# Spare bf16 products on TensorE ahead of the turns in the norms of two expert stages

### What does this kernel compute?

```python
x = x + attn_a(layernorm(x), ...)        # gated recurrence over 256 steps, 16 heads
x = x + ffn(layernorm(x), ...)           # first expert stage
x = x + attn_b(layernorm(x), ...)        # softmax attention with relative positions
x = x + ffn(layernorm(x), ...)           # second expert stage

def ffn(x):                              # x is (8, 256, 128), float32
    xf = x.reshape(-1, 128)              # 2048 tokens
    geglu = lambda x, w1, w2, w3: gelu(x @ w1) * (x @ w2) @ w3      # 128 -> 512 -> 128
    shared = geglu(xf, w1s, w2s, w3s)
    idx = argmax(xf @ Wg, axis=-1)       # one of 8 experts for each token
    final = sum over e of where(idx == e, geglu(xf, W1[e], W2[e], W3[e]), 0)
    return shared + final
```

### What does the change do?

In both expert stages, ahead of the turns of chunks 0, 1 and 2, TensorE computes products of `cb`, which holds four 128 x 128 constant matrices in bf16, with its first matrix, the identity. Each has 512 columns and writes a PSUM bank that nothing reads at that time: bank 5 in the first stage, bank 3 in the second, which the turns of chunk 3 overwrite later. The counts are 7, 5 and 4 in the first stage and 14, 5 and 4 in the second, 39 in all. One wait ahead of them, for the constants' conversion to bf16, is met long before. Nothing is removed and nothing else is moved.

```diff
+                def spare_products(count):
+
+                    for _ in range(count):
+                        nc.tensor.matmul(PS[:, 5 if f == 0 else 3], cb[:, 0], cb[:].rearrange("p a k -> p (a k)"),
+                                         start=True, stop=True)
+
+                pe.wait_ge(consts_cast.sem, consts_cast.item(3))
                 for c in range(NC - 1):
+                    spare_products(((7, 14)[f], 5, 4)[c])
                     turn_tiles(l, c, lambda n: xn[:, n, 0:D])
                 pe.wait_ge(ffn_here.sem, ffn_here.moved(5 + NE))
```

### What does the profiler show before the change?

One profiled execution on the slowest core, in us unless ns is written; L12 is line 12 of the kernel. 1 busy time (PEld: TensorE's weight loads), 2 busy tenths in 40 slices (PEclk: granted clock), 3 DMA queues, 4 the chain that ended last, 5 costly groups with the idle time before them and its releaser, 6 DMA issues. The chain is left out here.

```text
span 576.3 us, 14177 instructions
## 1 busy us (share of the span) xinstructions
PE 502.0 (87%) x4474; PEld 374.0 (65%) x4475; DVE 375.6 (65%) x953; ACT 345.1 (60%) x721; POOL 178.7 (31%) x280
## 2 busy tenths in 40 slices
PE   2999747897999997676999999999996899799997
PEld 1422126454999984355777777777775456799994
DVE  4599967363344437794898998999984382344444
ACT  5411028522455535884899999999995723355531
POOL 0277730046133340265022222322221027033330
PEclk9999977799899999995899999999999799899999
DMA  8990000001311108266943234224000001311105
GB/s 288 361 178 0 0 2 1 1 29 47 53 41 41 38 10 180 87 209 224 320 138 96 74 113 134 62 77 137 2 2 2 1 18 52 49 44 43 41 11 146
DMA packets 79502, 48.27 MB, mean 84 GB/s; under 512 B 11284, under 2 KB 75722, under 8 KB 79460
## 3 DMA queue, kind: packets, MB, share of 16 engines
q1 hardware_dynamic: 76968, 43.58, 26.8%
q0 software_dynamic: 2496, 4.22, 2.3%
HBM read 32.11 MB, written 16.58 MB: 84 GB/s over the span
## 5 line engine op out<-in xcount | busy, mean ns | idle before, releaser
L1443 ACT ACTIVATE xT<-PS,nmax 128x256 f32<-128x256 f32 x256 | 103.2, 522 | 6.8 <-DVE nmax L1234 6.4
L1232 DVE TENSOR_REDUCE mxs<-PS 128x4 f32<-128x1024 f32 x64 | 78.4, 1224 | 2.2
L1518 POOL DMA_INDIRECT token_out<-arena,slot_ids x46 | 45.2, 983 | 101.9 <-DVE arena L1110 99.8
L1450 ACT COPY arena<-PS 128x512 f32<-128x512 f32 x128 | 72.8, 660 | 0.3 <-PE PS L806 0.2
L1377 ACT ACTIVATE arena<-PS 128x512 f32<-128x512 f32 x46 | 27.5, 597 | 74.2 <-PE PS L629 74.2
L806 PE MATMUL PS<-C,xT 128*128 128x128 f32 x512 | 69.3, 278 | 2.3 <-ACT arena L1450 1.4
L1117 DVE TENSOR_TENSOR arena<-arena,PS 128x512 f32<-128x512 f32 x46 | 31.6, 688 | 58.2 <-PE PS L636 53.2
L806 PEld LDWEIGHTS PS<-C,xT 128*128 128x128 f32 x512 | 57.2, 142 | 8.8 <-ACT arena L1450 3.6
L1512 POOL DMA_INDIRECT slot_rows<-xn,slotu x32 | 31.1, 971 | 82.7 <-DVE slotu L1065 73.6
L1229 DVE COPY_PREDICATED PS<-msk,PS 128x512 f32<-128x512 uint8 x64 | 44.4, 693 | 17.9 <-POOL nsd_now L1559 7.6
L1503 POOL TENSOR_TENSOR arena<-arena 128x512 f32<-128x512 f32 x32 | 40.4, 1267 | 38.1 <-DVE arena L954 34.4
(11 more groups left out here) (150 smaller groups left out, 887.5 us busy)
## 6 DMA issues: line engine op xcount, KB each, us to landing
arena<-query_parts SPq DMA_DIRECT2D x96, 128.0 KB
query_parts<-arena SPq DMA_DIRECT2D x12, 384.0 KB, 3.3
w<-w_dram SPq DMA_DIRECT2D x2, 2048.0 KB, 14.0
arena<-key_parts SPq DMA_DIRECT2D x24, 128.0 KB
slot_rows<-crow SPq DMA_DIRECT2D x2, 1483.5 KB, 11.6
arena<-slot_rows SPq DMA_DIRECT2D x46, 64.5 KB, 1.8
w3t<-w_dram SPq DMA_DIRECT2D x8, 256.0 KB, 6.3
arena<-token_out SPq DMA_DIRECT2D x8, 256.0 KB, 3.6
```

The source lines that it names most:

```text
L1232: nc.vector.tensor_reduce(mxs[:, k % 2], main, AX_X, ALU.max).then_inc(s_max.sem, 1)
L1443: nc.scalar.activation(pr[:, k % 2, a], main[:, a], ACT.Exp, scale=SCALE, bias=nmax[:, (k // HG) % 2, h:h + 1]).then_inc(s_exp.sem, 1)
L1450: nc.scalar.copy(prT[:, k % 2, 2 * a:2 * a + 2].rearrange("p a t -> p (a t)"), PS[:, 5 + a])\
L1518: pool.indirect_dma_start(token_out[:, :], bass.IndirectOffsetOnAxis(ap=slot_ids[:, s:s + 1], axis=0), er[:, s], None, bounds_check=TOK - ...
```

### How long did it take before?

| what | value |
|---|---|
| median of 3 runs | 582.44 us |
| lowest, highest | 578.22, 583.10 us |
| the profiled execution's own time | 578.09 us |
| its span | 576.3 us |
| TensorE products, busy | 502.0 us (87%) |
| VectorE, busy | 375.6 us (65%) |
| ScalarE, busy | 345.1 us (60%) |
| GpSimd, busy | 178.7 us (31%) |
| mean granted clock of TensorE, share of full speed | 0.951 |

### Faster or slower?

About level: a run takes 0.45% less time than it did.

With the change the kernel took 577.84 us (median of 20 runs, 577.15 to 579.69), against 581.16 us of the kernel before in as many runs (578.02 to 583.59). The ratio is 0.9955, 95% interval 0.994 to 0.9971; of 581.16 us that is 2.6 us, with 1.7 to 3.5 us by the interval. The two medians by themselves lie 3.3 us apart.

A forecast was written before the change was run, and what follows sets the result against it. It took the kernel to be bound there by a chain from ScalarE's normalising through TensorE's turns to the routing. Terms of 0.65, 0.40 and 0.15 us gave 1.2 us per stage, 2.4 in both: 582.4 - 2.4 = 580.0 us, range 576.3 to 582.8.

The forecast's parts named there:

- the idle wait itself is not to be won, but the clock at the norm's end is: Second-stage norm: not TensorE's idle 3.32 us but what then runs slowly at clock 0.50 can be won back.
- The two larger terms: End of the second norm: last turns start 0.65 us late behind a half-clock shared product, and take 1.06, not 0.66 us: 0.40.
- The third term: End of the norm: the router's last product, partly at half clock, adds perhaps 0.15 us more.
- the added work fits: TensorE's waits in the norms: fourteen products make 3.4 us against the idle 3.32; the smaller groups stay inside their waits.
- the gain reaches the end: Behind the norms, the stage waits for the routing, so both stages' 2.4 us should shorten the whole: 580.0 us.
- The way to end slower: Norm waits: clock falls anyway, products at 0.48 us overrun by 3.4 and 1.8 us: 587.6 us; slower by over 1%: 0.04.

### Why was the prediction right?

The main cause: TensorE's granted clock fell to 0.50 (1.2 GHz) while the norm's rows were being made, and the last turns and products, on which the routing waits, ran at that level. Spare products of 512 columns in those waits hold it at 1.00. Seven traces, of the two kernels and of five variants, hold fourteen norms. From the last chunk's statistics to the start of the routing the six norms with the products took 9.23 or 9.24 us; the eight norms without them, or with products of 16 columns, took 10.23 to 10.97 us. With the same number of products of 16 columns the kernel took 1.0006 of its time before (0.9984 to 1.0027), with those of 512 columns 0.9955 (0.994 to 0.9971). The clock rose in every execution and not only in the profiled one: its mean over the span was 0.963 to 0.967 in the twenty of the changed kernel, 0.943 to 0.954 in 42 of the kernel before, and 0.943 to 0.951 in ten with 16 columns.

Point by point:

- That the idle wait itself is not to be won, but the clock at the norm's end is: right. ScalarE normalises a chunk in 1.65 us before and after. TensorE's clock at the end of the second norm (450 to 452 us) went from 0.50 to 1.00.
- The two larger terms, 0.65 us for the last turns starting late and 0.40 us for their running slowly: right in size. In the second stage the delay behind the ready rows went from 0.65 to 0.05 us, as the shared product ahead of the turns took 1.02 instead of 1.91 us, and the turns went from 1.06 to 0.66 us.
- The third term, 0.15 us for the router's products: mis-sized. It depends on when the clock rises again. In the second stage of the two profiled kernels it was zero, 1.79 us both times; over all the traces the products took 1.79 to 2.53 us in norms without the full spare products and 1.79 us in every norm with them. So the gain of a norm was not 1.2 us each time but 1.0 to 1.7 us.
- That the added work fits: right. Fourteen products took 3.19 us, estimated at 3.4 us, and the turns after them still waited 0.30 us for their rows; after the groups of five and four the turns waited 0.44 and 0.69 us.
- That the gain reaches the end, because the routing is what the stage waits for: right in the sum, 2.6 us by the ratio against the forecast 2.4 us, but incomplete as a mechanism. The prediction let everything that the routing gains through to the end. In the two profiled executions the norms gained 1.25 and 1.00 us, and behind the routing, from the slot numbers to the stage's first sum of expert rows into `x`, the changed kernel took 1.43 us longer in the first stage (98.95 to 100.38) and 0.65 us longer in the second (98.64 to 99.29); the spans were 576.3 and 576.4 us. In the first stage this happened at the first expert tile, where TensorE idles about 4 us and then runs at the lower clock for a stretch of varying length: a lead of 1.37 us at that tile's turn was 0.16 us two turns later. In the second stage that lead went only from 0.46 to 0.29 us there, and where the rest of the 0.65 us went is open. With products in the wait for the first expert tile as well, the clock was 1.00 there, and the norms' products were still worth 2.15 us by the medians, 1.3 us by the ratios. In the one trace of each, about 2.2 of the 2.9 us that the norms gained was still there at the first sums into `x`. So the gain does not hang on the lower clock behind that wait.
- That the sum comes so close is in part luck. With the products the two norms together were shorter by 2.2 to 3.1 us, by the trace that they are compared with, and some of that was given back behind the routing, which the sum did not have.
- The time itself came out at 577.84 us, 2.2 us under the forecast 580.0 us and inside its range. The forecast started from 582.44 us, the median of three runs of the kernel before; over twenty runs that median is 581.16 us, which accounts for 1.3 us of it.
- The way to end slower, products that run at the lower clock and overrun their waits, did not come about: no window of these stretches shows less than 1.00.

The Trainium skill's page "TensorE: Matmul & The Clock Gate", Part 1, says that the throttled level is TensorE's default and activity releases it. The traces agree: 1.00 in all six norms with the products of 512 columns, 0.60 to 0.69 over the stretch in the others. The page adds that the moment of the change varies from run to run, because it is not tied to the kernel's start; the lengths of 10.23 to 10.97 us without the products, against 9.23 and 9.24 us with them, fit that.

What stays open: how much of the first norm's gain the first expert tile takes back on the average. From the slot numbers to the stage's first sum into `x` the first stage took 100.38 and 100.01 us in the two traces with products in the first norm and nothing at the first expert tile, and 98.95, 99.14 and 99.23 us in the three without. That points to a return of about 1 us. But in the second stage one trace without the full products took 100.69 us and two others 98.64 and 98.67 us, and the two with them took 99.29 and 98.64 us, so that stretch varies by itself, and few traces bear on it. With the products in the first norm alone the kernel took 1.0 us less, with an interval that reaches zero; with those in the second norm alone it took 2.2 us less, 0.9 to 3.5 us by the interval. How the gain divides between the two norms is not settled.

### What carries over to other kernels?

Where an engine chain ends in a few short TensorE products after a wait, compare their durations with the same products elsewhere and read the granted clock there: here 1.06 against 0.66 us for the last turns, and 1.91 against 1.02 us for the product ahead of them, told most of the gain beforehand. Fill such a wait with products that keep TensorE busy for about its length, on operands that are ready and a bank that nobody reads; as many products of 16 columns gained nothing here. Count only what runs slowly at the wait's end on the path, not the wait. Then look at the next long wait: in this kernel the wait for the first expert tile, filled alone, brought the kernel to 0.9949 of its time.

### What did the runs show of the hardware?

The lower level outlasts the wait ahead of it. After idle waits of about 4 us at the first expert tile TensorE had work again, and the clock over the ten microseconds around the first tiles was 0.66 to 0.85; with the wait filled by spare products it was 1.00. The Trainium skill's page "TensorE: Matmul & The Clock Gate", section "HAM oscillation — how this bites in real kernels", describes this for waits on DMA between blocks of products: the clock is low when the work resumes. The first stage of the changed kernel agrees: the eight products of the shared expert right behind the wait took 1.92 us, eight of the same ahead of it 1.05 us. In its second stage the clock fell only after the work had resumed. There the eight products behind the wait still took 1.06 us, and the next two groups of eight were the slow ones:

```profile
492.67 0.30 PE L626 MATMUL PS<-C,arena 128*128 128x128 f32 x1 [3.96 <-issue]
492.81 1.06 PE L555 MATMUL PS<-w3t,arena 128*128 128x128 f32 x8
...
493.81 1.87 PE L637 MATMUL PS<-arena 128*128 128x128 f32 x8
495.47 1.91 PE L644 MATMUL PS<-arena 128*128 128x128 f32 x8
```

The spread of a kernel's time goes with the clock too. Of 29 executions of the kernel before that were taken beside the variants, the eight from 582.64 us up had a mean granted clock of 0.943, the other 21 one of 0.950 to 0.954. None of the 50 executions with products of 512 columns in a norm took over 580.62 us. That the products are what keeps those long executions away is not shown, as in another set of 13 executions of the kernel before none took over 581.11 us either.
